# Label rows spread over 16 blocks of four partitions instead of the last 16 partitions

**Profile.** How to read it: one execution, slowest core, us unless ns; L and a number is a source line. 1 busy time by engine, 2 the same in 40 slices (tenths; PEclk the granted TensorE clock), 3 DMA queues, 4 the chain that set the end, 5 groups by cost and what they waited for, 6 DMA issues and landing times.

```text
span 233.3 us, 5489 instructions; the slowest of 8 cores (228.0 to 233.3 us)
## 1 busy us (share of the span) xinstructions
PE 187.9 (81%) x2011; PEld 149.2 (64%) x2011; DVE 187.9 (81%) x518; ACT 158.3 (68%) x297; POOL 131.8 (56%) x149
## 2 busy tenths in 40 slices
PE   0955995699999969999876878778769889889960
PEld 0312684488898857888756766567658677768540
DVE  3438799989999999789997779878799889538880
ACT  2019597989608967688866868668667888898210
POOL 8007571689895098987867584676854664220100
PEclk9985599799997999999999999999988999999955
DMA  5999999999999999999999999999999887520001
GB/s 133 309 295 315 305 319 320 331 308 286 357 251 363 298 307 274 292 325 281 291 334 253 304 281 260 293 264 297 282 265 281 258 279 260 187 105 0 3 24 40
DMA packets 8401, 59.67 MB, mean 256 GB/s; under 512 B 1580, under 2 KB 1837, under 8 KB 3730
## 3 DMA queue, kind: packets, MB, share of 16 engines
q0 software_dynamic: 5888, 42.10, 58.8%
q1 hardware_dynamic: 2482, 17.18, 23.9%
HBM read 64.24 MB, written 0.33 MB: 277 GB/s over the span
## 4 chain that ended last, share of the span: by engine, by line
DMA 34%; PE 31%; DVE 14%; issue 11%; POOL 5%; SPq 1%; ACT 1%; POOLq 0%; ACTq 0%
DMA raw<-adj_rows,half_index 18%; PE psum L462 10%; DMA raw<-at_own 8%; DMA x_all<-node_rows,index 8%; PE psum L369 7%; PE psum L446 5%; PE psum L358 5%; DVE junk L777 3%; PE psum L470 3%; POOL raw L988 2%; DVE row_hot L727 2%; DVE masked_own L695 2%; DVE stats L678 2%; POOL x L1008 1%; PE psum L525 1%
## 5 line engine op out<-in xcount | busy, mean ns | idle before, releaser
L594 ACT ACTIVATE masked<-psum,minus_one 125x448 fp8e4<-125x448 f32 x160 | 97.6, 634 | 28.7 <-PE psum L446 27.4
L462 PE MATMUL psum<-first,masked 125*128 125x257 f16 x640 | 100.2, 279 | 0.1
L777 DVE SCALAR_TENSOR_TENSOR junk<-raw 112x1250 fp8e4<-112x1250 f32 x64 | 94.5, 1484 | 2.8 <-DMA raw<-adj_rows,half_index 2.7
L446 PE MATMUL psum<-moving,raw 128*128 128x112 bf16 (+1 forms) x640 | 58.9, 216 | 20.5 <-issue 10.8
L446 PEld LDWEIGHTS psum<-moving,raw 128*128 128x128 bf16 (+1 forms) x640 | 47.2, 102 | 31.9 <-issue 13.6
L462 PEld LDWEIGHTS psum<-first,masked 125*128 125x128 fp8e4 x640 | 56.5, 100 | 5.7 <-ACT masked L594 0.3
L988 POOL DMA_INDIRECT raw<-adj_rows,half_index x32 | 40.1, 1252 | 16.8 <-PE psum L446 9.9
L1016 POOL TENSOR_TENSOR second<-wide,second 112x128 f16<-112x128 f32 x16 | 14.5, 904 | 41.9 <-ACT second L610 41.8
L369 PE MATMUL psum<-first,masked_own 125*128 125x128 f16 (+1 forms) x400 | 31.3, 234 | 1.4 <-POOL first L961 1.4
L369 PEld LDWEIGHTS psum<-first,masked_own 125*128 125x128 fp8e4 x400 | 27.0, 105 | 6.3 <-issue 3.0
L358 PE MATMUL psum<-raw 96*128 96x512 bf16 (+1 forms) x80 | 20.4, 351 | 7.2 <-DVE masked_own L695 7.2
(11 more groups left out here) (134 smaller groups left out, 206.5 us busy)
## 6 DMA issues: line engine op xcount, KB each, us to landing
ring<-at_own SPq DMA_DIRECT2D x5, 1562.5 KB, 22.8
raw<-at_own SPq DMA_DIRECT2D x2, 1562.5 KB, 29.6
x_all<-x_nodes SPq DMA_DIRECT2D x4, 640.0 KB, 19.9
at_keep<-at_own SPq DMA_DIRECT2D x1, 1562.5 KB, 13.5
raw<-y_t SPq DMA_DIRECT2D x1, 625.0 KB, 6.4
raw<-adj_rows,half_index POOLq DMA_INDIRECT x32, 20.0
x<-h_own SPq DMA_DIRECT2D x1, 320.0 KB, 40.3
ring<-y_nodes SPq DMA_DIRECT2D x1, 320.0 KB, 10.6
```

The lines of the kernel that those rows point to most:

```text
L446: last = nc.tensor.matmul(bank_of("group", n)[0:m, b * G:(b + 1) * G], raw16[:, g % SLOTS, j * ROWS:j * ROWS + m], moving[:, g % 2, :], st ...
L462: last = nc.tensor.matmul(sum_ps[g % 2][:, 0:SUM], masked[0:ROWS, n % MASKED, b * G:b * G + P], first[0:ROWS, j, :], start=j == 0, stop=j ...
L594: nc.scalar.activation(masked[0:ROWS, n % MASKED, 0:GROUP], bank_of("group", n)[0:ROWS, 0:GROUP], ACT.Relu, bias=minus_one[0:ROWS], satura ...
L777: nc.vector.scalar_tensor_tensor(out=junk[0:G, k % 2 * PART:(k % 2 + 1) * PART], in0=entries, scalar=1.0, in1=entries, op0=ALU.is_equal, o ...
```

**Starting point.**

| what | value |
|---|---|
| time, median of 3 runs | 231.69 us (230.65 to 234.97) |
| span of the profiled execution, slowest core | 233.3 us |
| spans of the 8 cores | 228.0 to 233.3 us |
| busy: TensorE, VectorE | 81%, 81% |
| busy: ScalarE, GpSimd | 68%, 56% |
| DMA moved | 59.67 MB, mean 256 GB/s |
| of it by GpSimd's gathers | 42.10 MB |
| chain of waits: DMA, TensorE, VectorE | 34%, 31%, 14% |

**Computes.**

```python
N, F, C = 5000, 128, 16          # nodes, features, classes; adj is 0/1, y is one-hot
h = relu(layernorm(x))
a = adj * (y @ y.T)              # layer 0 masks its matrix by equal labels
a = a / maximum(sum(abs(a), axis=1), 1e-12)
x = x + 0.9 * (a @ h) + 0.1 * h0
h = relu(layernorm(x))
x = x + relu(concat([h, adj @ h]) @ weight + bias)
```

**Patch.** The matmul of `raw` with `moving` sums over partitions, so rows may lie in any order if `moving` has the same. The 16 label rows now lie at the first partition of 16 blocks of four (partitions 0, 4, 8, 12, 48, ..., 60, 80, ..., 108); the 112 listed rows take the other places. A 0/1 matrix `laid` (template 2) permutes the finished list by a matmul (`spread_part`), and `half_index` is computed from its result on all 128 partitions (`spread_list_part`). The node gathers keep partitions 0 to 111. Templates 0 and 1 hold the permuted identity; for each tile GpSimd copies the labels into the label columns of one of them in three copies (`place_labels`), and TensorE transposes the template instead of the node block. The identity is no longer copied into each node buffer (`mark_slot` is gone). `check` now runs over all 128 partitions. The copy of the next tile's labels to `moving` moves from group 7 to group 8 (`MOVE`). GpSimd builds the templates with 14 small instructions at the start.

```diff
-    MOVE = 7
+    MOVE = 8
-    Y_AT, X_AT, H_AT, A_AT = G, G + C, G + C + F, G + C + 2 * F
+    Y_AT, X_AT, H_AT, A_AT = 0, C, C + F, C + 2 * F
+    LABEL_RUNS = ((0, 4), (48, 4), (80, 8))
+    BETWEEN = ((16, 32), (64, 16), (112, 16))
+    LAID = 14
...
+                def spread_part(k):
+                    n = PARTS[k][2]
+                    at = 2 * sum(m for _, _, m in PARTS[:k])
+                    pe.wait_ge(templates_ready, 1)
+                    pe.wait_ge(list_copied, k + 1)
+                    nc.tensor.matmul(spread_ps[:, at:at + 2 * n], laid, entries_of[:, at:at + 2 * n],
+                                     start=True, stop=True).then_inc(list_spread, 1)
...
                         if sums == LIST_AT:
                             list_part(0)
+                        if sums == LIST_AT + 1:
+                            spread_part(0)
                         sum_own(sums)
...
-                    pe.wait_ge(node_in[g % NODE_SLOTS], 16 * (g // NODE_SLOTS + 1))
-                    pe.wait_ge(slots_marked, min(g + 1, NODE_SLOTS))
+                    pe.wait_ge(labels_placed, len(LABEL_RUNS) * (g + 1))
                     wait_bank(pe, "moving", g)
-                    nc.tensor.transpose(bank_of("moving", g)[:, 0:G], nodes[g % NODE_SLOTS][0:G, 0:P],
+                    nc.tensor.transpose(bank_of("moving", g)[:, 0:G], template[0:G, g % 2, :],
                                         ident[0:G, 0:G]).then_inc(moving_turned, 1)
...
                     if g == 0 and q == 8:
                         list_part(1)
+                    if g == 1 and q == 1:
+                        spread_part(1)
...
+                def spread_list_part(k):
+                    n = PARTS[k][2]
+                    at = sum(m for _, _, m in PARTS[:k])
+                    v.wait_ge(list_spread, k + 1)
+                    link(nc.vector.tensor_scalar(spread_list[:, at:at + n], spread_ps[:, 2 * at:2 * at + n], float(ROWS), float(N),
+                                                 ALU.mult, ALU.add))
+                    link(nc.vector.tensor_tensor(spread_list[:, at:at + n], spread_list[:, at:at + n],
+                                                 spread_ps[:, 2 * at + n:2 * at + 2 * n], ALU.add))
                     for h in range(HALVES):
-                        nc.vector.tensor_scalar(half_index[0:G, h, at:at + n], listed[0:G, at:at + n], float(HALVES), float(h),
-                                                ALU.mult, ALU.add)
+                        last = nc.vector.tensor_scalar(half_index[:, h, at:at + n], spread_list[:, at:at + n], float(HALVES),
+                                                       float(h), ALU.mult, ALU.add)
+                    last.then_inc(list_ready, 1)
...
-                    entries = raw[0:G, g % SLOTS, i * PART:(i + 1) * PART]
+                    entries = raw[:, g % SLOTS, i * PART:(i + 1) * PART]
...
-                def mark_slot(s):
-                    nc.gpsimd.tensor_copy(nodes[s][0:G, 0:G], ident[0:G, 0:G]).then_inc(slots_marked, 1)
+                def place_labels(g):
+                    pool.wait_ge(templates_ready, 1)
+                    pool.wait_ge(node_in[g % NODE_SLOTS], 16 * (g // NODE_SLOTS + 1))
+                    if g >= 2:
+                        pool.wait_ge(moving_turned, g - 1)
+                    c = Y_AT
+                    for at, n in LABEL_RUNS:
+                        nc.gpsimd.tensor_copy(template[0:G, g % 2, at:at + 4 * n:4],
+                                              nodes[g % NODE_SLOTS][0:G, c:c + n]).then_inc(labels_placed, 1)
+                        c += n
...
-                    nc.gpsimd.indirect_dma_start(nodes[g % NODE_SLOTS][0:G, G:NODE], None, node_rows,
+                    nc.gpsimd.indirect_dma_start(nodes[g % NODE_SLOTS][0:G, :], None, node_rows,
...
                 for h in range(HALVES):
                     gather_raw(SLOTS - 1, h)
+                place_labels(0)
                 start_tile(0)
...
                         gather_raw(g + SLOTS, 0)
+                    if g + 1 < LISTED:
+                        place_labels(g + 1)
                     if g > 0:
                         low_tile(g - 1)
```

More of the change, by code:

```diff
@@ L137, in listed_path @@
         before = sb("before", [P, P], BF16)
+        template = sb("template", [P, 3, P])
+        place_no = sb("place_no", [P, 1])
+        entries_of = sb("entries_of", [P, 2 * LISTED])
+        spread_list = sb("spread_list", [P, LISTED])
         ones16 = sb("ones16", [P, P], BF16)
@@ L185, in listed_path @@
         list_ps = bank(6)[:, REST:REST + 2 * LISTED]
+        spread_ps = bank(6)[:, REST + 2 * LISTED:REST + 4 * LISTED]
+        laid = template[:, 2, :]
         product_ps = turn_ps + [sum_ps[LISTED % 2]]
@@ L189, in listed_path @@
         constants = sem("constants")
-        CONSTANTS = 18
+        CONSTANTS = 16
         labels_cleared = sem("labels_cleared")
@@ L221, in listed_path @@
         list_ready = sem("list_ready")
-        slots_marked = sem("slots_marked")
+        laid_out = sem("laid_out")
+        templates_ready = sem("templates_ready")
+        list_copied = sem("list_copied")
+        list_spread = sem("list_spread")
+        index_ready = sem("index_ready")
+        labels_placed = sem("labels_placed")
         raw_in = [[sem(f"raw_in{k}_{h}") for h in range(HALVES)] for k in range(SLOTS)]
@@ L735, in finish_list @@
                     v.wait_ge(gathered_list, k + 1)
-                    link(nc.vector.tensor_scalar(listed[0:G, at:at + n], list_ps[0:G, 2 * at:2 * at + n], float(ROWS), float(N),
+                    nc.vector.tensor_copy(entries_of[0:G, 2 * at:2 * (at + n)],
+                                          list_ps[0:G, 2 * at:2 * (at + n)]).then_inc(list_copied, 1)
+                    v.wait_ge(list_copied, k + 1)
+                    link(nc.vector.tensor_scalar(listed[0:G, at:at + n], entries_of[0:G, 2 * at:2 * at + n], float(ROWS), float(N),
@@ L737, in finish_list @@
                                                  ALU.mult, ALU.add))
                     link(nc.vector.tensor_tensor(listed[0:G, at:at + n], listed[0:G, at:at + n],
-                                                 list_ps[0:G, 2 * at + n:2 * at + 2 * n], ALU.add))
+                                                 entries_of[0:G, 2 * at + n:2 * at + 2 * n], ALU.add))
+                    nc.vector.tensor_copy(index[0:G, at:at + n], listed[0:G, at:at + n]).then_inc(index_ready, 1)
                     nc.vector.tensor_scalar(filled[0:G, at:at + n], listed[0:G, at:at + n], float(N), None, ALU.is_lt)
-                    for h in range(HALVES):
-                        nc.vector.tensor_scalar(half_index[0:G, h, at:at + n], listed[0:G, at:at + n], float(HALVES), float(h),
-                                                ALU.mult, ALU.add)
@@ L744, in finish_list @@
-                    nc.vector.tensor_copy(index[0:G, at:at + n], listed[0:G, at:at + n]).then_inc(list_ready, 1)
+                def spread_list_part(k):
[6 more added lines that the diff above has]
+                                                 spread_ps[:, 2 * at + n:2 * at + 2 * n], ALU.add))
+                    for h in range(HALVES):
+                        last = nc.vector.tensor_scalar(half_index[:, h, at:at + n], spread_list[:, at:at + n], float(HALVES),
+                                                       float(h), ALU.mult, ALU.add)
+                    last.then_inc(list_ready, 1)
@@ L746, in _ @@
+                v.wait_ge(laid_out, LAID)
+                link(nc.vector.tensor_scalar(template[:, 1:3, :], template[:, 0, :].unsqueeze(1).to_broadcast([P, 2, P]),
+                                             place_no[:, 0:1], None, ALU.is_equal))
+                nc.vector.tensor_scalar(template[:, 0, :], template[:, 0, :], place_no[:, 0:1], None,
+                                        ALU.is_equal).then_inc(templates_ready, 1)
                 measure(0)
@@ L761, in _ @@
                         finish_list(0)
+                        spread_list_part(0)
                     if t == PARTS[0][1] + 1:
@@ L775, in check @@
                         v.wait_ge(own_counted, CHUNKS)
-                    entries = raw[0:G, g % SLOTS, i * PART:(i + 1) * PART]
-                    nc.vector.scalar_tensor_tensor(out=junk[0:G, k % 2 * PART:(k % 2 + 1) * PART], in0=entries, scalar=1.0, in1=entries,
-                                                   op0=ALU.is_equal, op1=ALU.is_equal, accum_out=fit[0:G, k:k + 1],
+                    entries = raw[:, g % SLOTS, i * PART:(i + 1) * PART]
+                    nc.vector.scalar_tensor_tensor(out=junk[:, k % 2 * PART:(k % 2 + 1) * PART], in0=entries, scalar=1.0, in1=entries,
+                                                   op0=ALU.is_equal, op1=ALU.is_equal, accum_out=fit[:, k:k + 1],
                                                    saturate=False).then_inc(checked, 1)
@@ L836, in check_listed @@
                     v.wait_ge(checked, LISTED * PIECES)
```

(36 more changed lines are left out.)

**Estimate beforehand.** The prediction took the gathers to bound the kernel from about 108 to 205 us. It summed 231.7 us, less 11.6 for faster gathers, plus 2.4 for added steps, to 222.5 us, range 216 to 232.

**After the run.** Change in run time: +22.5%.

The changed kernel takes 287.3 us, the median of four executions, against 232.1 us before. The ratio is 1.2248, with a 95% interval of 1.2131 to 1.2365; it leaves out executions in which one die was disturbed, so it is a little under the quotient of the medians. The kernel is 22% slower.

What follows compares the result with a forecast made beforehand.

Steps and rivals of the forecast that it cites:

- some small copies: Label copies per tile on GpSimd, busy under 7 of 10 us; counted within 2.4 us of added cost.
- The gathers set the pace before: From about 108 to 205 us the kernel waits for gathers: a tile costs 9.2 us, against TensorE's 7.1.
- The gain of the layout: Raw gathers need 7/8 of their time; a tile costs 10.6% less, 8.2 us; 11.6 us saved over twelve tiles.
- 281/320 = 0.88: Gather rate over first-stage rate, read as 112 of 128 partitions: paths of the last 16 half idle or idle.
- The costs in the first stage: Before the tiles: a second list matmul wait and later first labels, partly hidden, within 2.4 us of added cost.
- The list's second step: A second wait for a matmul in the list, about 2 us on VectorE around 41 us.
- the first labels: They come only when GpSimd is through the third gather, near 70 us; part is hidden behind the gathers.
- The added steps as a whole: List wait, small copies per tile and late first labels, partly hidden behind gathers: 2.4 us in all.
- The rival: Rate set by memory or random rows, or skipped rows on few engines: only added steps stay, 234 us; no separate chance.

**Why the prediction was wrong.**

**The main cause.** The forecast was 222.5 us and the kernel takes 287.3 us. The loss is a new serial wait: the labels of the next tile are copied by GpSimd behind a gather issue which itself waits for half of the present tile. TensorE stood 41.7 to 46.1 us for these copies, on every core, and on the slowest core its busy time grew by 24.2 us for the same work, most of it in matmuls behind those pauses, with a granted clock of 0.66 to 0.68 in some stretches of 10 us. With the same copies made for the tile after next, and nothing else changed, the ratio to the kernel before went from 1.2248 to 1.0013. With the label rows put back in the last 16 partitions and the copies left behind the gather issue it stayed at 1.2189, so the new layout has no part in the loss that can be told.

**The step that failed.** The prediction counted the three copies per tile as "some small copies" on an engine that was busy under 7 of 10 us, part of 2.4 us in all. That weighs an engine by its load. (One of the rows that it read from, 100 to 110 us, has GpSimd busy 7.98 of 10 us.) What mattered was order: GpSimd works its list one by one, and the copies came after a wait for TensorE while TensorE then waits for the copies. The node rows that hold the labels were not late: their gather is issued two tiles before, and on the slowest core such a gather landed 4.9 to 13.0 us after its issue. In the kernel before, TensorE's transpose waited only for that landing and for a mark made early, so GpSimd's queue was not in its path. The diff shows this in two places: `turn_moving` changes its wait from `node_in` to `labels_placed`, and `place_labels(g + 1)` stands below `gather_raw(g + SLOTS, 0)`.

**The size of the copies.** The copies are short by themselves, 0.18 to 0.2 us each, but took up to 1.5 us beside one of VectorE's checks of `raw` (1.45 us each), and once on each core about 3.0 us beside a longer VectorE instruction. In the kernel before, no label copy stood in these tiles, but the issues of its gathers gave a hint (line, engine, operation, count, ns min/median/max, first and last start):

```profile
L988 POOL DMA_INDIRECT raw<-adj_rows,half_index x32: 940/1061/2093, 51.0 to 192.4; - x32
```

With the old rows and one late copy in place of three the time fell from 286.9 to 261.4 us, and the ratio from 1.2189 to 1.1256, so their number makes about two fifths of the loss when they stand late. With three copies a tile ahead TensorE waits at most 0.2 us for them; one copy a tile ahead was not run.

**The gathers set the pace before: borne out by the traces.** In the kernel before, the DMA share was 0.95 to 0.98 over 120 to 180 us on every core, and TensorE's waits before the matmuls that read `raw` were mostly for gathers or for nothing that the profile shows (7.2 and 10.8 us on the slowest core).

**The gain of the layout: the term was too large.** The forecast had a tile 10.6% shorter and 11.6 us saved; in the changed kernel the loss hides whatever there is of it. (The rows are skipped from the fourth tile on, which makes thirteen tiles and not twelve; that is about 1 us.) In kernels with the copies a tile ahead the rate was 288.5 GB/s with the old rows and 302.0 with the new, 4.7% more, and the time 2.9% shorter, about 6.7 us. The rates are of single traces on two chips; with the copies at the head of the loop, on one chip, the two layouts gave 273.1 and 273.4 GB/s and the same time. The forecast took 281/320 = 0.88 as the share of the way that was in use and saw 112/128 in it. But the windows that it took them from have a DMA share of 0.92 for the 281 GB/s and of 1.00 for the 320, so that the DMA engines had only 8% of idle time to win, and per busy time the rates are 305 and 320. Over 120 to 180 us the share was 0.94 to 0.96 with the old rows and 0.96 to 1.01 with the new, and the rate per busy time was 304 and 306 GB/s. So the nearness of 0.88 to 0.875 was chance, at least in part. That idle time was filled fits the mechanism, paths of the last 16 partitions that stand partly idle; that these paths are the cause was not tested. The Trainium skill (SBUF — State Buffer, section on door 1) says that each port serves blocks of four partitions which lie 32 apart. By that rule the old layout leaves four ports with four listed rows and twelve with eight, and the new one has seven on each; the gain agrees in sign, and no run here separates the ports.

**The costs in the first stage: small, as forecast.** The list's second step was put at about 2 us, and the first labels at "near 70 us". The first matmul with `moving` came 1.8 us later in the mean of the cores, from one profiled execution of each kernel, and the first template transpose started at 68.3 to 77.3 us by core.

**The added steps as a whole: too low.** With the copies a tile ahead and the old rows, what is left of the change costs 3.0% (2.3 to 3.8), about 7 us, not 2.4. GpSimd is the reason that the traces offer: over 120 to 180 us it was busy 42.7 us in the mean of the cores before and 50.0 us in that kernel. There TensorE waits 10.8 to 17.2 us by core for another piece of GpSimd's work, `low_tile`, for which it waited 0.2 to 0.6 us by core in the kernel before. That this wait makes the 7 us was read from the traces and not tested by a run.

**The rival.** The strongest way to the other side was that the gain does not come, by a rate set elsewhere or rows skipped on few engines, and it was priced at the same added steps, 234 us. So it missed the loss by the same step: it has no wait of TensorE for the copies.

**What to carry to other kernels.**

When a change puts a new step between two engines, write down the waits in front of that step in its engine's own order, not its length or the engine's load. A step that stands behind a wait for the consumer closes a loop, and the loop's length becomes the pace. Cure it by doing the step one round earlier: here a second buffer was already there, and changing g + 1 to g + 2 brought the kernel from 22% slower back to the time of the kernel before. A stall of TensorE is also dearer than it looks: here some 46 us of it came with 24 us of slower matmuls. And before a rate is read as a share of a path, divide it by the share of time in which the DMA engines were busy.

**What the hardware showed that was not expected.**

- A GpSimd copy of 112 x 4 numbers took 0.18 us alone. Beside one of VectorE's checks, which read two operands in SBUF and take 1.45 us, it took up to 1.53 us, and 3.03 us when it started 0.07 us after a VectorE instruction of 3.07 us with two operands in SBUF (`row_hot`, once on each core). So a copy takes about as long as what VectorE still has to do. The Trainium skill (SBUF — State Buffer, section "Who interferes with whom") says that a VectorE instruction with two SBUF inputs contends with a GpSimd instruction that reads SBUF, and that the one that comes second is blocked until the first has ended. The trace agrees: three copies from 162.90 to 165.46 us lie over checks of 162.47 and 163.85 us, 1.45 us each.
- The issue of an indirect gather is longer in the same way: about 1.0 us free, 2.27 us when it started 0.05 us after a check (160.62 after 160.57). Less the check's remaining 1.40 us that leaves 0.87 us. Two other gather issues of the changed kernel, begun with 0.81 and 1.12 us of a check left, took 1.69 and 2.03 us, which leaves 0.88 and 0.91 us.
- TensorE's matmuls ran at about half speed after a pause of 4.04 us (0.86 us for a group of four in the chain, against 0.45) and at full speed after one of 2.69 us in another kernel, where the granted clock of the two windows around it is 1.00. The levels are 1.2 and 2.4 GHz.
- Spreading one idle partition in eight over 16 blocks, instead of leaving the last 16 partitions out, went with a rise from 288.5 to 302.0 GB/s per core for random-row gathers where the DMA share was 0.94 or more, in one trace of each, and with none where the copies held the kernel (273.1 and 273.4 GB/s).
